# Attention inside a three-layer kernel: input and residual rows in four buffers, softmax sums turned back beside the values' projection, projection one slot later

**Profiler page.** The page is one execution under the profiler, slowest core; times in us unless marked ns, Lnnn a source line. Parts: engine busy times, 40 slices in busy tenths (PEclk is TensorE's granted clock), DMA queues, the critical chain, the costliest instruction groups (busy, mean ns, idle before and its releaser), DMA issues. The chain is left out here.

```text
span 4494.1 us, 121554 instructions
## 1 busy us (share of the span) xinstructions
PE 4084.1 (91%) x35360; PEld 3364.3 (75%) x35360; DVE 2974.4 (66%) x10981; ACT 3164.0 (70%) x6214; POOL 1884.9 (42%) x3120
## 2 busy tenths in 40 slices
PE   7999999999999999999799958999969996799998
PEld 5777777677777777677577748999857785699997
DVE  4665665665666665665699924777769996177778
ACT  4666666666666666666699935777769996377777
POOL 4333343333333334333344402555554442055556
PEclk8999999999999999999899979999989998899999
DMA  4555555555555555555388879999636776999984
GB/s 115 142 142 147 143 142 146 143 142 146 145 142 144 145 141 145 146 142 136 109 232 234 232 251 344 334 341 334 215 122 204 229 230 208 351 340 334 334 293 137
DMA packets 728658, 910.16 MB, mean 203 GB/s; under 512 B 49056, under 2 KB 413088, under 8 KB 724384
## 3 DMA queue, kind: packets, MB, share of 16 engines
q1 hardware_dynamic: 728480, 908.26, 67.5%
HBM read 471.87 MB, written 234.88 MB: 157 GB/s over the span
## 5 line engine op out<-in xcount | busy, mean ns | idle before, releaser
L251 DVE TENSOR_REDUCE at_row_max<-at_bank_s 128x2 f32<-128x512 f32 x1024 | 701.8, 685 | 293.2 <-PE at_bank_s L368 293.0
L317 ACT ACTIVATE at_pT<-at_bank_sT 128x512 f32<-128x512 f32 x1024 | 581.8, 597 | 42.2 <-PE at_bank_sT L380 35.7
L380 PE MATMUL at_bank_sT<-at_packed 128*128 128x256 f32 x2048 | 520.8, 336 | 0.7 <-ACT at_pT L317 0.5
L225 POOL TENSOR_TENSOR at_var_eps<-at_mean_var,at_eps 128x2 f32<-128x2 f32 x256 | 50.4, 197 | 1083.4 <-DVE at_mean_var L298 1083.4
L324 ACT ACTIVATE at_parts<-at_bank_kq 128x1024 fp32r<-128x1024 f32 x256 | 262.3, 1024 | 303.2 <-PE at_bank_kq L404 303.2
L368 PE MATMUL at_bank_s<-at_packed 96*128 96x256 f32 x2048 | 425.4, 307 | 10.4 <-DMA at_packed<-at_parts 1.0
L219 POOL TENSOR_SCALAR at_xn<-at_x_in,at_mean_var,at_rstd 128x128 f32<-128x128 f32 x512 | 404.1, 798 | 0.5
L292 DVE RECIPROCAL at_recip<-at_bank_o 128x8 f32<-128x8 f32 x256 | 53.1, 208 | 521.7 <-PE at_bank_o L453 521.7
L380 PEld LDWEIGHTS at_bank_sT<-at_packed 128*128 128x128 f32 x2048 | 328.5, 190 | 43.7 <-issue 2.0
L337 ACT ACTIVATE at_heads<-at_bank_o 128x512 f32<-128x512 f32 x256 | 152.8, 597 | 280.1 <-PE at_bank_o L388 280.1
L368 PEld LDWEIGHTS at_bank_s<-at_packed 96*128 96x128 f32 x2048 | 313.8, 191 | 41.7 <-issue 22.4
(11 more groups left out here) (206 smaller groups left out, 11428.9 us busy)
## 6 DMA issues: line engine op xcount, KB each, us to landing
at_packed<-at_parts SPq DMA_DIRECT2D x1024, 192.0 KB, 3.3
ab<-po_ab_out SPq DMA_DIRECT2D x16, 4096.0 KB, 23.3
to_a_in<-ab SPq DMA_DIRECT2D x128, 512.0 KB, 5.2
to_b_in<-ab SPq DMA_DIRECT2D x128, 512.0 KB, 6.8
ab<-pi_ab_out SPq DMA_DIRECT2D x16, 4096.0 KB, 23.6
ti_a_in<-ab SPq DMA_DIRECT2D x128, 512.0 KB, 5.1
ti_b_in<-ab SPq DMA_DIRECT2D x128, 512.0 KB, 6.9
at_x_in<-in_x SPq DMA_DIRECT2D x256, 128.0 KB, 2.9
```

Of the source, the lines that this page charges most:

```text
L251: nc.vector.tensor_reduce(row_max[s.buf(0)][:, :, h], bank_s[h % 2][:].rearrange("p (t k) -> p t k", t=QT), AX_X, ALU.max).then_inc(row_ma ...
L317: nc.scalar.activation(pT[s.buf(-1)][pair][:, t, :, :].rearrange("p h q -> p (h q)"), bank_sT[t][:], ACT.Exp, scale=SCALE).then_inc(p_set, 1)
L380: last = nc.tensor.matmul(bank_sT[t][:, i * T:(i + 1) * T], packed[b][:, h, KEYS, t * P:(t + 1) * P], packed[b][:, h, QUERIES, :], start=T ...
```

**Old kernel.**

| what | value |
|---|---|
| time, median of 3 runs | 4492.48 us (4492.17 to 4494.28) |
| profiled execution, its own time | 4495.93 us |
| its span | 4494.1 us |
| PE busy over the span | 4084.1 us (91%) |
| ACT busy | 3164.0 us (70%) |
| DVE busy | 2974.4 us (66%) |
| POOL busy | 1884.9 us (42%) |
| mean granted clock of TensorE | 0.974 |

**Reference program.**

```python
zn = (z - mu) * rsqrt(var + EPS) * ln_g + ln_b
qkv = (zn @ w_qkv + b_qkv).reshape(B, L1, L2, 3, H, hd)      # L1 = L2 = 256, H = 4, hd = 32
q, k, v = qkv[..., 0, :, :], qkv[..., 1, :, :], qkv[..., 2, :, :]
attn = einsum('brqhd,brkhd->brhqk', q, k) * hd ** -0.5
attn = softmax(attn, axis=-1)
out = einsum('brhqk,brkhd->brqhd', attn, v).reshape(B, L1, L2, D)
return z + (out @ w_proj + b_proj)                           # then x = triangle(triangle(x))
```

**Change tried.**

- `x_in` and `x_res` have four buffers each instead of two. The load of `x_res` is issued in the same slot as before for row s-1, but POOL adds the projection's bias to it for row s-3 instead of s-2, and the waits ahead of both loads are for older rows.
- The transposes of the sums move on TensorE from the end of a slot to after the second scores of the next; the reciprocal moves on DVE from the slot's end to after the second maximum.
- The small matmuls that turn the reciprocals back move from after the first scores to the end of a slot, ahead of the weighted values, and write the half of `bank_v` in which the projection also lands, instead of the sums' half of `bank_o`. They therefore wait for the `y` of the row before (`y_set`).
- The multiplication into `attT` is done after the fourth maximum; the projection and the addition into `y` are done one slot later (row s-4), and the store one more (s-5). The pipeline drains one slot longer.
- On DVE the statistics of row s+4 move up to after the first maximum.
- On ACT the first exponential goes ahead of the high part, and the copy into `heads` behind the negated maxima. On TensorE the third transposed scores go ahead of the fourth scores.

The diff, cut to the lines that change and the nearest line above them:

```diff
@@ -55,7 +55,7 @@
...
 
-        x_in = [sb(f"x_in{i}", [P, QT, D]) for i in range(2)]
+        x_in = [sb(f"x_in{i}", [P, QT, D]) for i in range(4)]
@@ -76,7 +76,7 @@
...
         max_hl = [sb(f"max_hl{i}", [P, QT, HD], BF16) for i in range(2)]
-        x_res = [sb(f"x_res{i}", [P, QT, D]) for i in range(2)]
+        x_res = [sb(f"x_res{i}", [P, QT, D]) for i in range(4)]
@@ -92,7 +92,8 @@
...
         w_loaded, consts_set, w_gained, w_mm, w_set = (sem(n) for n in ("w_loaded", "consts_set", "w_gained", "w_mm", "w_set"))
-        x_loaded, res_loaded, y_stored = ([sem(f"{n}{i}") for i in range(2)] for n in ("x_loaded", "res_loaded", "y_stored"))
+        x_loaded, res_loaded = ([sem(f"{n}{i}") for i in range(4)] for n in ("x_loaded", "res_loaded"))
+        y_stored = [sem(f"y_stored{i}") for i in range(2)]
@@ -122,7 +123,7 @@
...
 
-        AHEAD, BEHIND, LOOP_FROM = 5, 4, 8
+        AHEAD, BEHIND, LOOP_FROM = 5, 5, 8
@@ -151,9 +152,9 @@
...
                 def slot(sp, s):
-                    if s.has(-4):
-                        sp.wait_ge(y_set, s.row(-3))
-                        sp.dma_start(out_v[s.row(-4)], y[s.buf(-4)][:]).then_inc(y_stored[s.buf(-4)], 16)
+                    if s.has(-5):
+                        sp.wait_ge(y_set, s.row(-4))
+                        sp.dma_start(out_v[s.row(-5)], y[s.buf(-5)][:]).then_inc(y_stored[s.buf(-5)], 16)
@@ -162,11 +163,11 @@
...
                     if s.has(-1):
-                        wait(sp, x_bias_set, s.row(-2))
-                        sp.dma_start(x_res[s.buf(-1)][:], x_v[s.row(-1)]).then_inc(res_loaded[s.buf(-1)], 16)
+                        wait(sp, x_bias_set, s.row(-4))
+                        sp.dma_start(x_res[s.buf(-1, 4)][:], x_v[s.row(-1)]).then_inc(res_loaded[s.buf(-1, 4)], 16)
                     if s.has(5):
-                        wait(sp, xn_set, s.row(4))
-                        sp.dma_start(x_in[s.buf(5)][:], x_v[s.row(5)]).then_inc(x_loaded[s.buf(5)], 16)
+                        wait(sp, xn_set, s.row(3))
+                        sp.dma_start(x_in[s.buf(5, 4)][:], x_v[s.row(5)]).then_inc(x_loaded[s.buf(5, 4)], 16)
@@ -207,16 +208,16 @@
...
                         wait(pool, zT_done, s.row(2))
-                    if s.has(-2):
-                        b = s.buf(-2)
-                        pool.wait_ge(res_loaded[b], (s.turn(-2) + 1) * 16)
-                        wait(pool, y_set, s.row(-3))
-                        nc.gpsimd.tensor_tensor(x_bias[b][:], x_res[b][:], proj_bias[:].rearrange("p (a c) -> p a c", a=1).to_broadcast([P, QT, D]),
+                    if s.has(-3):
+                        b, b4 = s.buf(-3), s.buf(-3, 4)
+                        pool.wait_ge(res_loaded[b4], (s.turn(-3, 4) + 1) * 16)
+                        wait(pool, y_set, s.row(-4))
+                        nc.gpsimd.tensor_tensor(x_bias[b][:], x_res[b4][:], proj_bias[:].rearrange("p (a c) -> p a c", a=1).to_broadcast([P, QT, D]),
...
                         for t in range(QT):
-                            last = nc.gpsimd.tensor_scalar(xn[b][:, t, :], x_in[b][:, t, :], mean_var[b][:, t, 0:1], rstd[b][:, t:t + 1],
+                            last = nc.gpsimd.tensor_scalar(xn[b][:, t, :], x_in[s.buf(3, 4)][:, t, :], mean_var[b][:, t, 0:1], rstd[b][:, t:t + 1],
@@ -252,11 +253,16 @@
...
                     maximum(0)
+                    if s.has(4):
+                        b = s.buf(4)
+                        dve.wait_ge(x_loaded[s.buf(4, 4)], (s.turn(4, 4) + 1) * 16)
+                        for t in range(QT):
+                            last = nc.vector.bn_stats(stats[b][:, t, :], x_in[s.buf(4, 4)][:, t, :])
+                        last.then_inc(stats_set, 1)
+                    maximum(1)
                     if s.has(-3):
-                        dve.wait_ge(recip_turned, s.row(-2))
-                        wait(dve, proj_done, s.row(-3))
-                        nc.vector.tensor_tensor(attT[:], bank_o[:, SUM], heads[:, OUT], ALU.mult).then_inc(att_set, 1)
-                    maximum(1)
+                        dve.wait_ge(sums_turned, s.row(-2))
+                        nc.vector.reciprocal(recip[:], bank_o[:, SUM].rearrange("p (t h d) -> p t h d", t=QT, h=H)[:, :, :, 0]).then_inc(recip_set, 1)
@@ -265,20 +271,18 @@
...
                     maximum(2)
-                    if s.has(-3):
-                        b = s.buf(-3)
-                        dve.wait_ge(proj_done, s.row(-2))
-                        dve.wait_ge(x_bias_set, s.row(-2))
-                        wait(dve, y_stored[b], s.turn(-3) * 16)
+                    if s.has(-4):
+                        b = s.buf(-4)
+                        dve.wait_ge(proj_done, s.row(-3))
+                        dve.wait_ge(x_bias_set, s.row(-3))
+                        wait(dve, y_stored[b], s.turn(-4) * 16)
...
                                                 ALU.add).then_inc(y_set, 1)
-                    if s.has(4):
-                        b = s.buf(4)
-                        dve.wait_ge(x_loaded[b], (s.turn(4) + 1) * 16)
-                        for t in range(QT):
-                            last = nc.vector.bn_stats(stats[b][:, t, :], x_in[b][:, t, :])
-                        last.then_inc(stats_set, 1)
                     maximum(3)
+                    if s.has(-3):
+                        dve.wait_ge(recip_turned, s.row(-2))
+                        wait(dve, proj_done, s.row(-3))
+                        nc.vector.tensor_tensor(attT[:], bank_v[:, QT * D:2 * QT * D], heads[:, OUT], ALU.mult).then_inc(att_set, 1)
@@ -287,9 +291,6 @@
...
                         nc.vector.tensor_tensor(max_hl[b][:, :, 1:2 * H:2], row_max[b][:], max_hl[b][:, :, 0:2 * H:2], ALU.subtract).then_inc(max_split, 1)
-                    if s.has(-2):
-                        dve.wait_ge(sums_turned, s.row(-1))
-                        nc.vector.reciprocal(recip[:], bank_o[:, SUM].rearrange("p (t h d) -> p t h d", t=QT, h=H)[:, :, :, 0]).then_inc(recip_set, 1)
@@ -317,13 +318,13 @@
...
 
+                    exps(0)
...
                                              bank_kq[:].rearrange("p (a n t) -> p a n t", a=2, n=1).to_broadcast([P, 2, 2, T]), ACT.Identity).then_inc(hi_split, 1)
-                    exps(0)
@@ -331,15 +332,15 @@
...
                     exps(3)
-                    if s.has(-2):
-                        act.wait_ge(pv_done, s.row(-1))
-                        wait(act, att_set, s.row(-2))
-                        nc.scalar.activation(heads[:], bank_o[:], ACT.Identity).then_inc(heads_copied, 1)
...
                                              scale=-1.0).then_inc(neg_max_set, 1)
+                    if s.has(-2):
+                        act.wait_ge(pv_done, s.row(-1))
+                        wait(act, att_set, s.row(-2))
+                        nc.scalar.activation(heads[:], bank_o[:], ACT.Identity).then_inc(heads_copied, 1)
@@ -390,13 +391,6 @@
...
                     scores(0)
-                    if s.has(-3):
-                        pe.wait_ge(recip_set, s.row(-2))
-                        for t in range(QT):
-                            for h in range(H):
-                                last = nc.tensor.matmul(bank_o[HD * h:HD * (h + 1), T + t * P:T + (t + 1) * P], recip[:, t, h:h + 1].to_broadcast([P, HD]),
-                                                        ident[:], start=True, stop=True)
-                        last.then_inc(recip_turned, 1)
@@ -406,18 +400,23 @@
...
                     if s.has(-3):
-                        pe.wait_ge(att_set, s.row(-2))
+                        pe.wait_ge(heads_copied, s.row(-2))
+                        for t in range(QT):
+                            last = nc.tensor.transpose(bank_o[:, T + t * P:T + (t + 1) * P], heads[:, T + t * P:T + (t + 1) * P], ident[:])
+                        last.then_inc(sums_turned, 1)
+                    scoresT(1)
+                    if s.has(-4):
+                        pe.wait_ge(att_set, s.row(-3))
...
                             pe.wait_ge(v_copied, s.row(2))
-                        elif s.has(-4):
-                            pe.wait_ge(y_set, s.row(-3))
+                        elif s.has(-5):
+                            pe.wait_ge(y_set, s.row(-4))
...
                         last.then_inc(proj_done, 1)
-                    scoresT(1)
                     scores(2)
+                    scoresT(2)
                     scores(3)
-                    scoresT(2)
@@ -426,9 +425,20 @@
...
                     scoresT(3)
+                    if s.has(-3):
+                        pe.wait_ge(recip_set, s.row(-2))
+                        if s.has(-4):
+                            pe.wait_ge(y_set, s.row(-3))
+                        elif s.has(1):
+                            pe.wait_ge(v_copied, s.row(2))
+                        for t in range(QT):
+                            for h in range(H):
```

(16 more changed lines are left out.)

**After the run.** Slower: a run takes 2.0% more time than it did.

The changed kernel takes 4586.3 us (median; 4580.2 to 4589.9), the kernel before 4493.38 us beside it: a ratio of 1.0204, 95% interval 1.0187 to 1.0222. It is slower by about 93 us, outside the range that was given, and on the other side of the kernel before.

What follows compares the result with a forecast made beforehand. The prediction took a new loop through `y` to bound the attention slot: 3.40, 2.61 and 2.00 us make 8.01, plus 0.1 is 8.1; saving 0.1 to 0.2 us in some 250 slots, taken as 38 us, gives 4454 us, range 4400 to 4512.

Steps and rivals of the forecast that it cites:

- the slot's length of 8.1 us: Attention stage: one slot was to take 8.1 us, from a loop of 8.01 us plus 0.1, instead of about 8.2.
- the one loop over ACT, DVE and TensorE: Attention stage: lengths of 3.40 us to the end of `y`, 2.61 on TensorE and 2.00 on ACT, 8.01 us in all.
- a slot earlier than it is used: Attention stage: the residual row's earlier load was to remove POOL's wait for its transfer, 137 us in all.
- full clock throughout: Attention stage: TensorE was taken as 95% busy at full clock.
- The removal of TensorE's wait for the normalised row: Attention stage: TensorE stands 71 us for `xn`; without that, a slot would take 8.2 less 71/232, about 7.9 us.
- The new loop through `y`: Attention stage: the reciprocals' turn now waits for `y`, closing a loop of 8.01 us, 8.1 with handoffs less overlap.
- 0.1 for handoffs: Attention stage, loop through `y`: handoffs between its twelve steps, less overlap, were to add 0.1 us to 8.01.
- The way to the other side: Attention stage: handoffs in the twelve-step loop cost 0.3 us, a slot 8.3, the time about 4517 us; slower had chance 0.20.

**Why the prediction was wrong.**

The forecast was 4454 us, faster by 38; measured were 4586.3 us, slower by 93. The main cause comes first.

**The main cause, which it missed: the move of the statistics closed a loop through the transfer queue.** The change moves the statistics of row s+4 on DVE from behind the low part to ahead of the second maximum, and so ahead of the low part. The input load that they need is the last of six transfers that SyncE issues after the previous slot's low part. In the profile after, the low part's start, the four moves into `packed` (0.76 us later, then 2.84 to the next issue), the residual load (0.90), the input load and its landing (2.78), statistics, second maximum and reciprocal (1.11 together) follow one another with no time to spare, 8.39 us from one low part to the next. DVE waits 334 us for the input row, where it waited for none before. With only that load issued one slot earlier, at the front of a slot, the changed kernel took 4404.14 us; with only the statistics put back in their old place, 4408.48 us. Either edit opens the loop and gives back about 180 us, so it was this loop that held the slot.

The step that failed is the slot's length of 8.1 us, which the prediction took from the one loop over ACT, DVE and TensorE. It gave the input load and the statistics no term, though the change moves them, and the path that it left out takes 8.4 to 8.5 us. Of the loads it counted only the residual row's, as loaded "a slot earlier than it is used". That was so already in the kernel before; after the change it is two slots. Nor is "one slot ahead" a time: the input load, issued in the slot ahead of its use, left at 1203.88, and its reader stood ready at 1205.18.

The Trainium skill, "DMA: Bandwidth & Descriptors", section "Rules for kernel authors", says to issue a transfer early and wait for its semaphore late. The trace agrees: the change kept the issue where it was and made the wait early, and the load needed 2.8 us from issue to its reader. For a transfer that GpSimd issues, the Trainium skill, "DMA: Bandwidth & Descriptors", section "Anatomy of one DMA", puts most of a fixed cost of about 2 us down to the confirmation that the last byte has landed. This load is issued by SyncE, and the runs here show only the whole, a median of 2.9 us to landing, and not its parts.

**A small part of the loss is the clock.** In ten slots of the changed kernel between 100 and 1900 us TensorE's granted clock fell to 0.50, the level of 1.2 GHz, for about 3.4 us each in the three looked at. These slots took 9.1 to 9.6 us where the median is 8.48, and together they lose about 9 us. The prediction reckoned with full clock throughout. Neither the kernel before nor the changed kernel with the load issued earlier shows such a fall in that time.

**The removal of TensorE's wait for the normalised row was right, and undersized.** The prediction put it at 71 us over 232 slots, 0.31 us a slot. With the four buffers, the older waits and POOL's older row alone the kernel took 4386.88 us, 106 us less, and a slot went from 8.19 to 7.79 us, 0.40 less. The 71 us were the matmuls' share alone; the weight loads of the same line are listed apart with 104.7 us, and the two overlap by an amount that the list does not give. Whether that makes up the difference, no run shows.

**The new loop through `y` was right as a mechanism, and oversized.** This loop runs from the first exponential over the high part, the low part, the third maximum and `y` to the turn of the reciprocals, on through the weighted matmuls and the maxima's turn, and over three copies on ACT back to the exponential. The prediction added lengths to 8.01 us and allowed 0.1 for handoffs: 8.1 us. With the input load issued one slot earlier, this loop does set the slot, at 7.81 us in the timeline. The steps from start to start there, beginning with the first exponential, are 0.49 to the high part, 1.06 to the low part, 0.60, 0.60 to `y`, 0.56 to the turn, 0.43 and 0.87 for turn and values, 0.91 for the sums, 0.31 for the maxima's turn, 1.04, 0.49 and 0.45 for ACT's three copies. Lengths added up are 0.2 us too long. Operations back to back on one engine start up to 0.1 us before the one ahead ends by the profile, and the turn of the reciprocals took a step of 0.43 instead of the 0.57 in the kernel before; together that outweighs the handoffs. This loop has a price too: with the load issued earlier the kernel took 4404.14 us, with none of the reordering 4386.88 us. Taking the third maximum out of the loop, on top of the earlier load, brought 4255.47 us.

Here is a timeline of one turn of the loop, in the changed kernel with the load issued earlier:

```profile
1203.99 0.60 ACT L318 ACTIVATE at_pT<-at_bank_sT 128x512 f32<-128x512 f32 x1
...
1204.48 1.02 ACT L326 ACTIVATE at_parts<-at_bank_kq 128x1024 fp32r<-128x1024 f32 x1
...
1205.54 0.69 DVE L271 TENSOR_TENSOR at_parts<-at_bank_kq,at_parts 128x512 fp32r<-128x512 f32 x1 [0.50 <-ACT at_parts L326]
...
1206.14 0.68 DVE L252 TENSOR_REDUCE at_row_max<-at_bank_s 128x2 f32<-128x512 f32 x1
...
1206.74 0.41 DVE L279 TENSOR_TENSOR at_y<-at_bank_v,at_x_bias 128x256 f32<-128x256 f32 x1
...
1207.30 0.64 PE L436 MATMUL at_bank_v<-at_ident,at_recip 128*32 128x128 f32 x16 [0.69 <-DVE at_y L279]
...
1207.73 1.07 PE L389 MATMUL at_bank_o<-at_pT,at_v 128*32 128x256 f32 x16
...
1208.60 1.07 PE L389 MATMUL at_bank_o<-at_pT,at_ones 128*32 128x256 f32 x16
...
1209.51 0.28 PE L449 MATMUL at_bank_T<-at_ident_bf,at_max_hl 128*32 128x128 bf16 x2
...
1209.82 1.02 ACT L337 ACTIVATE at_packed<-at_bank_T 32x1024 fp32r<-32x1024 f32 x1 [2.49 <-PE at_bank_T L449]
...
1210.86 0.60 ACT L343 ACTIVATE at_heads<-at_bank_o 128x512 f32<-128x512 f32 x1
...
1211.35 0.38 ACT L347 ACTIVATE at_v<-at_bank_v 128x256 f32<-128x256 f32 x1
...
1211.80 0.60 ACT L318 ACTIVATE at_pT<-at_bank_sT 128x512 f32<-128x512 f32 x1
```

The low part waits for the high part, the turn for `y`, ACT's negated maxima for the maxima's turn, and the next exponential comes 7.81 us after the last.

**The way to the other side was named with the wrong cause.** The prediction gave a slower outcome a chance of 0.20 and had it come from dearer handoffs in the `y` loop. With `y` moved ahead of the third maximum in the changed kernel, TensorE's 162 us of waiting for it went, and the time fell by 18 us only. A wait on the fullest engine, 162 us long and in every slot, was slack inside a longer loop.

**What stays open.** Of the 87 us between the two spans, 7.5 lie behind the second stage's first load, which the change does not touch. Against the kernel before, the changed kernel with the load issued earlier shows 1.9 us there, with the statistics put back 1.5 us less, with `y` ahead of the third maximum 7.1, and with the earlier load and `y` ahead both 6.5; the kernel before with the four buffers alone shows 1.1. It does not go with the length of the attention stage, each figure is one execution, and no run isolates it.

**What to carry to other kernels.**

In a software pipeline the slot is as long as its longest loop of waits, so for every operation that is moved, look up what it waits for and at what time that arrives, transfers and their place in the issuing queue among them, and walk the loop through them as well as the one over the engines. Add the steps from start to start, not the lengths; such a sum always comes out as the distance, so look whether any step has time to spare, and open the loop by an edit to be sure. Where one loop holds the slot, an edit in another shows almost nothing (18 us for taking the third maximum out of the `y` loop) and its full worth (149 us) once the first is opened.

**What the runs showed of the hardware.**

SyncE's queue issues one transfer after another, and a place in it has a price: the four moves into `packed` kept it 2.65 us (2.84 to the next issue), and the load behind them 0.90 us more, so the last load of the slot left 4.5 us after the low part had begun although nothing but the queue held it. Moving that one issue to the front of the slot made the kernel 182 us faster with the same transfers and bytes. The transfer did not leave sooner after a low part (4.52 us), but it now carried the row that is needed one slot later, and had 8.98 us instead of 2.78 until its reader.

TensorE's granted clock fell from 1.00 to 0.50, from 2.4 to 1.2 GHz, in ten slots of the changed kernel. In the longest of them it had stood 0.80 us for the maxima and 0.73 us for `y` before, and the 16 matmuls of the values took 2.00 us instead of 1.07. In the slot that begins at 1207.77 it stood 0.63 and 0.73 us for the same two and kept the full clock.

TensorE's busy share is a poor measure of the work left. It reads 791.53 of 800 us, 99%, in the kernel before with four buffers alone, at 7.79 us a slot. The changed kernel with the load issued earlier and `y` ahead of the third maximum does the same matmuls in 7.23 us, where it reads 774.51 of 800 us, 97%.
